# One repeating program per engine in place of a loop with barriers, in a two-attention transformer block

**Profiler page.** One profiled execution on the slowest core, in us unless ns is written; L12 is line 12 of the kernel. 1 busy time (PEld: TensorE's weight loads), 2 busy tenths in 40 slices (PEclk: granted clock), 3 DMA queues, 4 the chain that ended last, 5 costly groups with the idle time before them and its releaser, 6 DMA issues. The chain is left out here.

```text
span 3087.4 us, 84336 instructions
## 1 busy us (share of the span) xinstructions
PE 2619.3 (85%) x34975; PEld 1639.9 (53%) x34975; DVE 1971.6 (64%) x4304; ACT 1793.6 (58%) x2803; POOL 1396.2 (45%) x1952
## 2 busy tenths in 40 slices
PE   2769799897989979798897979979797997979877
PEld 0336547364564736556473655737455473645626
DVE  6267584756848476684757658575675847568463
ACT  1246557474665747566474656647465574756645
POOL 2025437262552636346172543717264372625526
PEclk9779899898999989899898989989898998989979
DMA  1000000000000000000000000000000000000000
GB/s 38 1 4 2 9 2 6 5 5 6 2 9 1 6 5 2 9 2 9 2 6 5 2 9 2 6 5 6 5 2 9 2 6 5 2 9 2 9 1 5
DMA packets 21119, 17.14 MB, mean 6 GB/s; under 512 B 1872, under 2 KB 20464, under 8 KB 20592
## 3 DMA queue, kind: packets, MB, share of 16 engines
q1 hardware_dynamic: 20720, 11.28, 1.2%
HBM read 7.08 MB, written 4.19 MB: 4 GB/s over the span
## 5 line engine op out<-in xcount | busy, mean ns | idle before, releaser
L869 POOL TENSOR_TENSOR pl<-scratch,ph 128x256 f16<-128x256 f32 x1280 | 816.2, 670 | 241.4 <-ACT ph L509 240.0
L830 POOL TENSOR_TENSOR km<-front_space,head_rows 96x512 f16<-96x512 f16 x268 | 270.4, 1036 | 1083.9 <-PE scores_a L947 839.6
L860 POOL TENSOR_TENSOR kql<-scratch,kqh 128x512 f16<-128x512 f32 x256 | 289.7, 1157 | 336.7 <-ACT kqh L509 336.7
L1374 ACT ACTIVATE scratch<-scores_b 128x1024 f32<-128x1024 f32 x320 | 327.5, 1024 | 157.0 <-PE scores_b L1156 133.5
L1585 DVE TENSOR_REDUCE tops<-peaks_b 128x2 f32<-128x1024 f32 (+2 forms) x384 | 321.3, 865 | 118.7 <-PE peaks_b L1116 118.5
L1439 DVE TENSOR_REDUCE amin<-peaks_a 128x2 f32<-128x512 f32 (+1 forms) x448 | 307.4, 686 | 115.9 <-PE peaks_a L913 112.3
L1299 ACT ACTIVATE front_space<-scores_a 128x512 f32<-128x512 f32 x448 | 265.8, 593 | 187.5 <-PE scores_a L947 186.6
L909 PE MATMUL peaks_a<-mask_a,identb 128*128 128x512 bf16 x448 | 192.9, 431 | 188.5 <-issue 124.3
L509 ACT ACTIVATE ph<-scratch 128x1024 f16<-128x1024 f32 x320 | 337.9, 1056 | 5.4
L1178 PE MATMUL out_b<-vbh,ph 128*128 128x65 f16 x2560 | 284.8, 194 | 0.0
L1180 PE MATMUL out_b<-vbh,pl 128*128 128x65 f16 x2560 | 284.2, 193 | 0.0
(11 more groups left out here) (319 smaller groups left out, 6930.6 us busy)
## 6 DMA issues: line engine op xcount, KB each, us to landing
x_in<-in_L_attn_a_x SPq DMA_DIRECT2D x17, 256.0 KB, 2.7
out<-x_b SPq DMA_DIRECT2D x16, 256.0 KB, 2.3
kqh<-in_L_attn_b_Wkv SPq DMA_DIRECT2D x1, 1024.0 KB, 5.0
scratch<-in_L_attn_b_Wq SPq DMA_DIRECT2D x1, 512.0 KB
wout<-in_L_attn_b_Wout SPq DMA_DIRECT2D x1, 512.0 KB
scratch<-in_L_attn_a_Wqkv SPq DMA_DIRECT2D x1, 192.0 KB
nv_sb<-in_L_attn_b_null_kv SPq DMA_DIRECT2D x12, 4.0 KB
wproj<-in_L_attn_a_Wproj SPq DMA_DIRECT2D x1, 64.0 KB
```

Of the source, the lines that this page charges most:

```text
L830: nc.gpsimd.tensor_tensor(km[0:ROWS, kt % 3, g * GR:(g + 1) * GR, :], ka4[0:ROWS, g, kt * P:(kt + 1) * P].unsqueeze(1).broadcast_to([ROWS, ...
L860: nc.gpsimd.tensor_tensor(kql[:, a % 8 // 4, pair_of(a), :], raw[:, a % 8, :], kqh[:, a % 8 // 4, pair_of(a), :], ALU.subtract).then_inc(b ...
L869: ins = nc.gpsimd.tensor_tensor(pl[:, f % RING, s], pf[:, f % 3, s], ph[:, f % RING, s], ALU.subtract)
L1374: act.activation(pf[:, f % 3, :], Z1[:], ACT.Exp).then_inc(b_exp, 1)
```

**Old kernel.**

| quantity | value |
|---|---|
| median of three runs | 3087.91 us |
| the profiled execution, its own time | 3089.29 us |
| its span | 3087.4 us |
| mean granted TensorE clock | 0.922 |
| instructions executed | 84,336 |
| busy: TensorE, VectorE, ScalarE, GpSimd | 2619.3, 1971.6, 1793.6, 1396.2 us |
| store of a sequence issued, seventh to ninth | 1463.96, 1645.74, 1829.10 us |

**Computes.**

```python
x = L0_attn_a_x                                                # (16, 512, 128) f32
x = x + attn_a(layernorm(x), Wqkv, Wproj)                      # 16 heads of 8, window 128 plus every 64th key
x = x + ffn(layernorm(x), W_r, W_k, W_v, mu_r, mu_k)
x = x + attn_b(layernorm(x), g, b, Wq, Wkv, q_scale, k_scale, null_kv, Wout)   # 16 heads of 64
x = x + ffn(layernorm(x), W_r, W_k, W_v, mu_r, mu_k)

# ffn: r = sigmoid(xr @ W_r.T); k = relu(xk @ W_k.T)**2; out = r * (k @ W_v.T)
#      xr, xk = mixes of x and of x shifted down by one row
# attn_b: q, k l2-normalised, 2 null keys, distance bias, causal softmax over 514 keys
```

**Modification.** The three kinds of block and the loop become one block, in which each engine's program holds all sixteen sequences. `woven` repeats the string of an engine and gives each kind of step its own start (`LAG`), so that a pass may hold the last steps of one sequence and the first steps of another in a mixed order; steps of sequences below 0 or above 15 are left out. No semaphore is cleared. Each wait is for `at(s, count)`, which adds the increments that the earlier sequences have given. Where the barrier used to protect a buffer there are new waits: on `va_ready`, `vg_ready` and `a_keys` in TensorE's queue, on `b_added` ahead of the copy to `x_f`, and on `x_copied` ahead of the next write to `x_next`. The copy to `x_f` moves from front step 13 to projection step "stats 1". The strings of all five engines are new.

```diff
+LAG = {
+    "SP": {"F": 146, "P": 108, "Z": 116, "S": 80, "V": 32},
+    "POOL": {"F": 126, "P": 108, "Z": 116, "S": 80, "V": 32},
+    "PE": {"F": 120, "P": 108, "Z": 117, "S": 81, "V": 32},
+    "ACT": {"F": 120, "P": 107, "Z": 118, "S": 80, "V": 32},
+    "DVE": {"F": 123, "P": 108, "Z": 121, "S": 80, "V": 32},
 }
...
-        FRONT = list(range(A0, NF)) + list(range(A0))
...
-        BOTH = {e: woven(letters) for e, letters in WEAVE.items()}
-        PROJECT_ONLY = {e: [("F", n) for n in range(A0)] for e in WEAVE}
-        FRONT_ONLY = only("F", BOTH)
-        BACK_ONLY = only("ZPSV", BOTH)
+        STEPS = {"Z": NB, "F": NF, "P": len(STEPS_P), "S": 2 * NFILL, "V": H}
+
+        def woven(engine):
+
+            count = {c: -LAG[engine][c] for c in STEPS}
+            order = []
+            for c in WEAVE[engine] * (NS + 4):
+                seq, n = divmod(count[c], STEPS[c])
+                count[c] += 1
+                if 0 <= seq < NS:
+                    order.append((c, seq, n))
+            return order
...
+        each = {s.num: n for s, n in EACH.items()}
+        now = [0]
+
+        def at(s, count):
+
+            return now[0] * each[s.num] + count
...
                         w = min(i + 1, 2) * P
-                        if i == 3:
-                            pe.wait_ge(a_masked, h0 // GR + 1)
+                        if u == 0:
+                            pe.wait_ge(va_ready, at(va_ready, 1))
+                        if i < 3:
+                            pe.wait_ge(a_keys, at(a_keys, 3 * ((h0 + nh - 1) // GR + 1)))
+                        else:
+                            pe.wait_ge(a_masked, at(a_masked, h0 // GR + 1))
...
-                        if n == 13 and has_attention:
-
-                            act.wait_ge(FR.f_done, 1)
-                            if has_back:
-                                act.wait_ge(b_added, 1)
-                            copy(x_f[:], x_next[:])
...
+                        if kind == "stats" and a == 1:
+
+                            act.wait_ge(FR.f_done, at(FR.f_done, 1))
+                            if now[0] > 0:
+                                act.wait_ge(b_added, at(b_added, 0))
+                            copy(x_f[:], x_next[:]).then_inc(x_copied, 1)
...
             nc.all_engine_barrier(sems_to_clear=range(x_loaded.num, last_sem.num + 1))
 
-        streams(PROJECT_ONLY, None)
-        streams(FRONT_ONLY, None, load=x[1])
-        with nc.Fori(0, NS - 1) as seq:
-
-            streams(BOTH, seq, load=x[(seq + 2) % NS])
-        streams(BACK_ONLY, NS - 1)
+        streams()
```

More of the change, by code:

```diff
@@ L67 @@
     "PE": (
[L68 to L71, removed]
+        "FFFPPPPFFPPFFPPFPPFFPPPFFPPFFPFPPFFFPFPFFPPPPFFFFPPFPFPFFPPFFPPFFPFZZPFPFZFPFZFFPFZFFFPFZFFPFZPF"
+        "FFPFFZPFFPZFPZFFFZFPPPPFFZPFFPFFZFFPFPFZZFPPFFFFZZFFSSZFFFFZSSFFFZSSFZSSFZFSSFZVSSZVFFSSZVSSFZVS"
+        "SZSSZFFFFSSVFSSZZVSSFFVFSSFZZFVFFSSFFVSSZFVSSFZFSSFZVSSZVFFFFZSSVFFFZZVFFFZZVZZVFFFFFZZFFFFZZFFF"
+        "ZZZZZFFZZZFFZZZF"),
     "ACT": (
-        "PPPPPPPPFFFFFFFPPFFPPPFFPPFFFFPPPPFFFFPPPFFFFFFPPPPFPFFFPPFFPPPFFFFPPPFFFPFFFPPFFFFFFPPPFFFPFFFF"
-        "FPFPPFFFFFPPPFZZZZZZZZZZZZZZPZFFFFFPFFFPFFFPPFFFPSFFFSSFFFSSSFFFSSFSSSFSSFSFSFSSSSSZZZZZZZZZZZZZ"
-        "ZFFFSSFFSZSSFFSSFFSZFFSSFFZSFFFSSSFSSZZFFFSSFFFZZSFFSFFZZZZFFFFZZFFFZZFFFFFZZZZZFZZZFFZZFZZFFFZZ"
+        "PPPPPPPFFFFFFFFPPFFPPPFFPPPPPPFFFFPPPFFFFPPFFFFFFPPFPFFFPPPPPFFPPFFFFPPFFFFFFPFFFPFFFPPFFFPPPFFF"
+        "FFFPPFFFFFPPFPPPZZZZZZZZZZZZZZZZFFFFFPZFFFPFFFPPFFFSFFFSSFFFSSFFFSSFSSSSFSSFFSSFSSSSSFFFSZZZZZZZ"
+        "ZZZZZZZSSFFSSZFFSFFZSFFSSFFSSSFFFZSSFSZZSFFFSSFFFZZSFFSZZFFZZFFFFZZFFFZZFFFFFZZZZZFZZZFFZZFZZFFP"
         "VVVVVVVVVVVVVVVV"),
     "DVE": (
-        "PFPFPFPPFFFPPPPFFPPPFFPFFPFFPPPFFPPFFPPPFFPFFFFPFPPPFFPPPFFFPFFFPPZFPZFFPZFFFPZFFFPZFFFPZFFFPPFF"
-        "FPZFFFPZFPPPZFFPZPFFFPZZFFFZFPFFPZZFFFPPFFFPPZFFFZFFFFFFZZZFFFFZZVZVZVZFFFFFFVZZZVVZZVVVVFFFFFFF"
-        "FFFFFFFFVFFFFFVFFFVFFVFFFFVFFVFFFFFFZZZZZZZZZZZZZZZZZZFZZFFZZZFFZZFZZZFFSSSSSSSSSSSSSSSSSSSSSSSS"
+        "FZZFZZZFFPFPFPFPPFFFPPPPFFPPPPFFPFFPPPFFFFPFFPPPPFFPPFFFFPFPPPFFPPFFFPPPFFFZFPZFFPZFFFPZFFFPZPFF"
+        "FZFFFPPFFFPZFFFPPZFPPZFFPZPPFFFZPZFFFPFZFFPPFFFPZZFFFPZFFFZFFFZFFFZZFFFFZZVZVZVZZZZVFFFFFFVVZZVV"
+        "VVFFFFFFFFFFFFFFFFFFVFFVFFFVFFVFFFFVFFVFFFFFFZZZZZZZZZZZZZZZZZZFZZFFZZZFSSSSSSSSSSSSSSSSSSSSSSSS"
         "SSSSSSSSSSSSSSSS"),
+}
+LAG = {
[5 rows of a table added]
 }
@@ L381, in program @@
         b_added = sem("b_added")
+        x_copied = sem("x_copied")
         class Stream:
@@ new lines, in program @@
+        EACH = {a_proj: 8, a_hi: 8, a_stacked: 8, a_masked: 4, a_keys: 13, xh_ready: 1, xl_ready: 1, xg_ready: 1, va_proj: 1,
+                va_ready: 1, vg_proj: 1, vg_ready: 1, a_filled: len(SLOTS_A), a_peak: len(UNITS_A), a_gpeak: T - 2, a_lift: T,
+                a_lifted: T, a_scored: len(UNITS_T), a_exp: len(UNITS_T), a_gexp: T - 2, a_pv: len(UNITS_T), a_ot: T,
+                a_normed: T, a_oat: T, a_added: T, x_copied: 1,
+                b_xh: 1, b_xl: 1, xq_hi: 1, xq_lo: 1, b_proj: 16, b_raw: 16, b_sq: 16, b_ss: 4, b_clamped: 2, b_rn: 2, b_rns: 2,
+                b_fan: 16, b_norm: 16, b_nhi: 16, b_nlo: 16, vb_proj: 8, vb_hi: 8, vb_lo: 8, b_filled: len(SLOTS_B),
+                b_null: 2, b_peak: NFILL, b_lift: 2, b_aug: 2, b_nt: 2, b_nexp: 2, b_pnh: 2, b_pnx: 2, b_scores: NFILL,
+                b_exp: NFILL, b_phi: NFILL, b_plo: NFILL, b_pv: H, b_normed: H, b_obt: PAIRS, b_added: 1}
@@ L508, in copy @@
+        for st, norms in ((FR, 2), (BK, 3)):
+            EACH.update({st.var_ready: norms, st.rstd_ready: norms, st.ln_ready: norms + 1, st.turned: norms, st.f_xt: 2,
+                         st.f_mixed: 2, st.f_k: 1, st.f_r: 1, st.f_relu: 1, st.f_e: 1, st.f_e1: 1, st.f_gate: 1, st.f_ka: 1,
+                         st.f_v: 1, st.f_done: 1})
+        each = {s.num: n for s, n in EACH.items()}
+        now = [0]
+        def at(s, count):
+            return now[0] * each[s.num] + count
         def copy(o, i, **kw):
@@ L780, in _, with streams @@
                 v.wait_ge(pool_ready, 1)
[L782 to L789, removed]
+        def streams():
             def run(engine, front, proj, peaks, scores, heads):
                 step = {"F": front, "P": proj, "Z": peaks, "S": scores, "V": heads}
-                for c, n in order[engine]:
+                for c, seq, n in woven(engine):
+                    now[0] = seq
                     step[c](n)
@@ L809, in front @@
                         if n == AM:
-                            sp.wait_ge(a_added, T)
-                            sp.dma_start(x_in[:], load.rearrange("(t p) d -> p t d", p=P)).then_inc(x_loaded, 16)
+                            if now[0] + 1 < NS:
+                                sp.wait_ge(a_added, at(a_added, T))
+                                sp.dma_start(x_in[:], x[now[0] + 1].rearrange("(t p) d -> p t d", p=P)).then_inc(x_loaded, 16)
                     def peaks(n):
                         if n == NB - 1:
-                            sp.wait_ge(BK.f_done, 1)
-                            sp.dma_start(out[seq].rearrange("(t p) d -> p t d", p=P), x_b[:]).then_inc(x_stored, 16)
+                            sp.wait_ge(BK.f_done, at(BK.f_done, 1))
+                            sp.dma_start(out[now[0]].rearrange("(t p) d -> p t d", p=P), x_b[:]).then_inc(x_stored, 16)
                     run("SP", front, nothing, peaks, nothing, nothing)
-                    if has_back:
-                        sp.wait_ge(x_stored, 16)
+                    sp.wait_ge(x_stored, 16 * NS)
                 @block.gpsimd
@@ L923, in a_glob @@
                         n = 2 * (i - 1) * H
+                        pe.wait_ge(a_keys, at(a_keys, 13))
                         for g in range(GR):
@@ L954, in a_pvs @@
                         last = t + 1 == upto(UNITS_T, i)
-                        pe.wait_ge(a_exp, t + 1)
+                        pe.wait_ge(a_exp, at(a_exp, t + 1))
+                        if g == 0 and c == 0 and i == 0:
+                            pe.wait_ge(vg_ready, at(vg_ready, 1))
                         if g == 0 and c == 0 and i > 0:
-                            pe.wait_ge(a_ot, i)
+                            pe.wait_ge(a_ot, at(a_ot, i))
                         def to(h):
@@ L974, in front @@
                         if n == 3:
-                            turn_x(FR, 1 + 2 * before, FR.xn, SA)
+                            turn_x(FR, 1, FR.xn, SA)
                         if 6 <= n < 14:
@@ L1028, in front @@
                         if n >= AM:
-                            mix(FR, 1, n - AM)
+                            mix(FR, 2, n - AM)
                     def free_ring(m):
@@ L1037, in free_ring @@
                         if kind == "turn":
-                            pe.wait_ge(xq_hi if a else b_xl, 1)
-                        else:
-                            pe.wait_ge({"qk": b_raw, "v": vb_lo, "fan": b_norm}[kind], a + 1)
```

(73 more changed lines are left out.)

215 lines of the change are left out of this document (108 added, 107 removed).

**Predicted.** The prediction took TensorE to bound the kernel inside the repeating part; 8.8, about 2 and about 2 us made some 13 us per pass, fifteen passes 195 us, outer seams 8: 3088 - 203 = 2885 us, range 2830 to 2960 us.

**Effect.** Faster: a run takes 3.4% less time than it did.

The changed kernel takes 2983.11 us (median of four runs, 2980.81 to 2986.36) against 3087.41 us before: the ratio is 0.9664, interval 0.9647 to 0.9681. The gain of about 104 us is about half of the 203 us that was forecast, and the time lies outside the range of 2830 to 2960 us.

A forecast was written before the change was run, and what follows sets the result against it.

The forecast's parts named there:

- 8.8 us of dead time per pass: At the seam between two passes: removing barrier, clearing and branch was to save 8.8 us of dead time per pass.
- 2 us per pass because the first matmuls run at full clock: Behind the seam, where the granted clock was 0.50: first matmuls at full clock were to save about 2 us per pass.
- 2 us per pass because the tail of one sequence and the head of the next fill each other's gaps: Around the seam: tail and head of neighbouring sequences were to fill each other's gaps, saving about 2 us per pass.
- No loss by a new wait: TensorE's waits on masked keys and the x_f copy: not late; otherwise 14 us or more stalled per pass, about 3100 us.
- The two seams outside the loop, 8 us, and no gain at the two ends: Outside the loop: two seams at about 4 us each, another 8; front alone and back alone keep their length.

**Why the prediction missed: the seam was right, its sum was not.**

The direction and the place were right. The gain came from the seam between two passes: in the thirteen middle passes the stretch from the last sum of an attention to the first norm of the next sequence fell from 23.4 to 16.8 us, and the rest of a pass even grew, from 159.1 to 159.7 us. The main cause of the measured 104 us is that this dead time is gone, some 6.6 us in each of fifteen passes. VectorE used to stand idle for 6.7 us with the input of its next norm ready, and now does not stand idle there at all.

What made up the dead time was found by taking it away in steps. The loop alone cost 3.85 us per pass: with it written out, barrier and clearing kept, the kernel took 3032.58 us. Clearing the semaphores and holding the pass for its store cost about 1.2 us (3012.68 us with barriers that do neither), and the barrier with what it entails about 2.6 us (2966.44 us without it); a copy of 0.63 us that changed sides of the barrier blurs the line between these two. All together they are 7.7 us per pass. The prediction lumped these together and did not need to part them; but a reader who had unrolled the loop and kept the barrier would have had half of it.

The Trainium skill, "Advanced Engine Details and Errata", section "Control Flow Timing", gives a compare-and-branch of about 108 ns. The written-out loop saved 3.85 us per pass, so one such branch is by far not what the loop costs here; what else happens at the loop's end was not told apart, though 0.5 MB of instructions less are fetched without it.

The steps of the sum, each against what was measured:

- *8.8 us of dead time per pass.* Mis-sized. 8.8 us was TensorE's idle time, but VectorE was the engine on the path there, idle for 6.7 us. Once the seam was closed, TensorE still had to wait 2.3 us for VectorE's first reduction. The same view showed both numbers; the engine that the next step waits for sets which one counts.
- *2 us per pass because the first matmuls run at full clock.* The price was about right, but had no working: the one row named for it, 3.92 us of matmuls in 10 us (552 to 562 us), holds 5 us of the seam's own dead time, and counted from the first norm TensorE was busy for 6.7 of 10 us. And the event did not happen. With the dead time gone the granted clock in the 10 us behind the first norm rose only from 0.50 to 0.64, because TensorE is still busy only 5.9 of 10 us there and 11.3 of 16.8 us ahead of it. Twenty idle matmuls per pass in those gaps held it near full speed (0.97) and took the kernel from 2983.11 to 2952.93 us, 2.2 us per pass. That gain is therefore still open in the changed kernel. The Trainium skill, "TensorE: Matmul & The Clock Gate", section "Part 1: The HAM clock gate (the 'warmup' mystery)", has the clock follow how busy the array has been; the trace agrees, with 0.64 and 0.97 for the same stretch.
- *2 us per pass because the tail of one sequence and the head of the next fill each other's gaps.* This is the step that failed outright. VectorE still works off the whole feed-forward ahead of the next norm: the norm starts 0.1 us behind the last addition. The new order of steps, taken as a whole, did not help but hurt. With the old order in the new program the kernel took 2966.44 us, 17 us less. With the new order on four engines and the old one on GpSimd it took 2949.77 us, so the new order of the four is worth another 17 us, 0.8 us per pass of the 2 forecast; but the stretch from the last sum to the next norm is as long as with the old order everywhere (16.4 against 16.5 us), so it is not a gain by overlap at the seam. Moving the norms into the tail by hand, with a buffer of their own, brought 19 us and not the 73 to 133 expected of it. VectorE is nearly full there, 13.3 us busy of 16.8 already, time in which it is held included, and with the norms the feed-forward ahead of the last addition took 2.8 us longer.
- *No loss by a new wait.* The prediction feared only that a new wait on another sequence's step would come late, and thought it improbable. That held: in the kernel after, TensorE's waits name VectorE (306 us in the whole kernel), ScalarE (51 us) and a DMA (17 us), and never GpSimd's masked keys, and the norm that waits for the copy of x_f starts without idle time of VectorE. The loss came another way, by a collision that the prediction put at nothing. In the new order a small subtraction of VectorE on SBUF, 0.26 us long before, takes up to 2.29 us, and ends with GpSimd's burst of three long subtractions beside it (1664.94 + 2.29 = 1667.23; the burst ends at 1667.10). On average it takes 1.35 us in place of 0.26. With GpSimd's order alone put back the longest of them is 0.72 us and the kernel takes 2949.77 us, 33 us less than the change, of which VectorE's busy time accounts for 1.7 of 2.35 us per pass. The 1.6 us that open up at this subtraction are still there at the end of the attention, so they lie on the path. Other small operations of VectorE on SBUF grew as well with the new order and stay long with GpSimd's old one, 1.1 us per pass together; what holds them was not tried. The Trainium skill, "SBUF — State Buffer", section "SBUF: two separate sides", calls the port pair of VectorE and GpSimd an exclusive lock that whichever starts first holds for its whole instruction; VectorE takes part with an operation that has two inputs from SBUF, as this subtraction has, when GpSimd reads SBUF. The trace agrees that VectorE is held until GpSimd lets go. It was not let in at the end of one instruction, though: it started 0.1 us behind the start of the second of the three, of 1.16 us each, and was held over this one and the third, to the end of the burst.
- *The two seams outside the loop, 8 us, and no gain at the two ends.* Together they gave 15.7 us, 13.6 ahead of the first norm and 2.1 behind the last one. The two blocks ahead of the loop had barriers of their own: with the barriers kept but nothing cleared, and the old order, the first norm still starts at 191.4 us, without them at 179.8. Why two barriers are worth 11.6 us there was not looked into.

Per pass 13 us was forecast and 6.1 came. The misses are 2.1 us for TensorE's idle time taken for the path's, 2 for the clock, 2 for the overlap, and 2.35 for GpSimd's new order, by the run that put it back. That is 8.5 and not 6.9. Two gains stand against it: the new order of the other four engines is worth 0.8 us, a pass of 174.07 us with GpSimd's old order against 174.89 us with the old order everywhere, and writing out the loop also gave 0.7 us behind the seam, outside the dead time (from first norm to sum 158.4 against 159.1 us, at the same granted clock of 0.50). That the sum then closes is partly chance: the terms are not independent, since each also moves the clock, and the clock's share in the 2.35 us was not measured by itself.

**What to carry to other kernels.**

At a seam, read the idle time on the engine that the next step needs, and not on the busiest one, and then ask what will bound the seam once it is closed. Test a new schedule and the removal of a barrier apart from each other: here the removal gave 120 us, and the schedule that came with it took 17 of them back. Test the schedule engine by engine, too: four of the new orders were worth 17 us and the fifth, GpSimd's, cost 33. Looking at waits alone does not show two engines that hold each other up on SBUF; look up whether small operations of VectorE on SBUF have grown since the change.

**What the runs showed of the hardware.**

A hardware loop of 15 passes over some 4,900 matmuls, weight loads and instructions of the other engines cost 3.85 us per pass more than the same instructions written out (3087 against 3032.58 us), and the kernel with it fetched 5.18 MB of instructions against 4.64 MB written out.

Twenty more matmuls per pass, useless ones, made the kernel 1.0% faster (2952.93 against 2983.11 us) by keeping the granted clock at its upper level.

Four VectorE operations on SBUF, which take 1.11 us together when GpSimd is idle, take 3.4 us in the tail, some 15 us ahead of the next norm, beside GpSimd's twelve multiplications of 1.0 us, before the change and after it. In the kernel after:

```profile
1573.37 12.02 POOL L846 TENSOR_TENSOR km<-front_space,head_rows 96x512 f16<-96x512 f16 x12 [8.21 <-DVE front_space L1522]
...
1577.04 3.45 DVE L1430 TENSOR_SCALAR back_xn<-x_b,back_mv,back_rstd 128x128 f32<-128x128 f32 x4
```

About 2.3 us of VectorE's time in every pass lie there still; taking them away was not tried. A small subtraction of VectorE was held over two of GpSimd's instructions in a row in one kernel (2.29 us) and let in between two of them in another (0.72 us); why is open.
